# Order of the SyncE queue in two channel attentions, and the place where LayerNorm statistics are taken

**Profile.** One profiled execution on the slowest core, in us unless ns is written; L12 is line 12 of the kernel. 1 busy time (PEld: TensorE's weight loads), 2 busy tenths in 40 slices (PEclk: granted clock), 3 DMA queues, 4 the chain that ended last, 5 costly groups with the idle time before them and its releaser, 6 DMA issues.

```text
span 3006.6 us, 52391 instructions
## 1 busy us (share of the span) xinstructions
PE 2638.4 (88%) x19660; PEld 1604.9 (53%) x19774; DVE 1980.4 (66%) x4370; ACT 1515.6 (50%) x2989; POOL 1028.2 (34%) x1094
## 2 busy tenths in 40 slices
PE   4999897589999999869999999795899974689999
PEld 1555455345555555536666666563676752354556
DVE  7888414799999999765656565456455659754221
ACT  2555312289999999736666666311233335421110
POOL 6220000578888888713323232104111103200000
PEclk9999998899999999979999999796899996789999
DMA  5432000055556655430000000102322310020000
GB/s 124 75 73 52 33 1 20 5 98 115 113 115 117 117 116 110 85 137 1 1 1 1 1 1 1 41 1 47 59 53 55 61 55 4 1 82 1 7 7 15
DMA packets 376540, 150.30 MB, mean 50 GB/s; under 512 B 282688, under 2 KB 370880, under 8 KB 375296
## 3 DMA queue, kind: packets, MB, share of 16 engines
q1 hardware_dynamic: 376288, 146.95, 22.9%
HBM read 58.03 MB, written 15.47 MB: 24 GB/s over the span
## 4 chain that ended last, share of the span: by engine, by line
PE 54%; DVE 24%; DMA 7%; ACT 6%; POOL 3%; issue 3%; SPq 2%; another core or an unknown queue 1%; POOLq 0%; DVEq 0%; ACTq 0%
DVE l_mx L1511 12%; PE psum L990 11%; PE psum L1766 7%; PE psum L1011 7%; ACT l_probs_i L1575 5%; PE psum L301 4%; PE psum L1809 4%; PE psum L1758 4%; PE psum L282 2%; PE psum L1799 2%; PE psum L263 2%; SPq L507 2%; DMA l_max_dram<-l_nmaxt 2%; DVE l_nmax L345 2%; PE psum L1779 1%
## 5 line engine op out<-in xcount | busy, mean ns | idle before, releaser
L1511 DVE TENSOR_REDUCE l_mx<-psum 128x1 f32<-128x512 f32 x1024 | 630.7, 676 | 18.9 <-remote 17.9
L1575 ACT ACTIVATE l_probs_i<-psum,l_mx,l_sq 128x1024 uint8<-128x1024 f32 x512 | 611.5, 1200 | 22.4 <-PE psum L1407 21.4
L1665 POOL CAST l_probs_t<-l_probs_x 128x2048 bf16<-128x2048 uint8 x256 | 484.1, 1892 | 40.9 <-DMA l_probs_x<-l_probs_i 27.2
L415 ACT ACTIVATE l_probs<-psum 128x512 f32<-128x512 f32 (+1 forms) x512 | 250.9, 541 | 374.5 <-PE psum L285 216.6
L345 DVE TENSOR_REDUCE l_nmax<-psum 128x2 f32<-128x512 f32 (+1 forms) x512 | 294.0, 614 | 135.0 <-PE psum L266 107.6
L1420 PEld LDWEIGHTS psum<-l_v_nat,l_probs_t 128*128 128x128 bf16 x4096 | 241.2, 97 | 185.6 <-POOL l_probs_t L1665 10.6
L990 PE MATMUL psum<-l_yT,l_up 128*128 128x512 f32 (+2 forms) x640 | 288.3, 598 | 1.1 <-issue 1.1
L1910 ACT ACTIVATE l_swapped<-psum,l_cols 64x512 f32<-64x512 f32 x256 | 174.9, 683 | 207.5 <-PE psum L1766 204.3
L1420 PE MATMUL psum<-l_v_nat,l_probs_t 128*128 128x16 bf16 x4096 | 245.0, 170 | 7.3 <-POOL l_probs_t L1665 6.8
L1852 DVE SCALAR_TENSOR_TENSOR l_by_cos<-psum,l_cols,l_rope 128x512 f32<-128x512 f32 x128 | 96.1, 751 | 226.2 <-ACT l_swapped L1910 183.0
L263 PE MATMUL psum<-l_k_stack,l_q_stack 96*128 96x256 bf16 (+1 forms) x1024 | 192.8, 273 | 19.2 <-DMA l_k_stack<-l_parts_dram 12.8
(11 more groups left out here) (346 smaller groups left out, 4791.3 us busy)
## 6 DMA issues: line engine op xcount, KB each, us to landing
l_q_stack<-l_parts_dram SPq DMA_DIRECT2D x192, 64.0 KB
l_k_stack<-l_parts_dram SPq DMA_DIRECT2D x192, 64.0 KB
l_probs_x<-l_probs_i SPq DMA_TRANSPOSE x256, 2.8
l_parts_dram<-l_parts0q SPq DMA_DIRECT2D x16, 192.0 KB, 2.0
l_parts_dram<-l_parts0k SPq DMA_DIRECT2D x16, 192.0 KB, 4.4
l_parts_dram<-l_parts1q SPq DMA_DIRECT2D x16, 192.0 KB, 2.0
l_parts_dram<-l_parts1k SPq DMA_DIRECT2D x16, 192.0 KB, 4.6
x_res<-x SPq DMA_DIRECT2D x4, 512.0 KB, 5.8
```

Source lines behind the costliest of these rows:

```text
L1511: e.tensor_reduce(self.mx[:, n % 4, b:b + 1], self.kit.bank(u % MAX_RING), AX.X, ALU.max).then_inc(s.maximum, 1)
L1575: e.activation(self.probs_i[n % RING][:, half * HALF:(half + 1) * HALF], self.kit.bank(3 + 2 * (u % 2), 2), ACT.Exp, bias=self.mx[:, n % 4 ...
L1665: e.tensor_copy(self.probs_t[n % RING].rearrange("p (c two) n -> p c two n", two=2), pairs).then_inc(s.whole, 1)
```

**Old kernel.**

- median of 3 runs: 3014.43 us (3008.18 to 3014.64)
- the profiled execution: 3008.38 us, its span 3006.6 us
- PE busy: 2638.4 us (88%)
- DVE (VectorE) busy: 1980.4 us (66%)
- ACT (ScalarE) busy: 1515.6 us (50%)
- POOL (GpSimd) busy: 1028.2 us (34%)
- chain that ended last: PE 54%, DVE 24%, DMA 7%, ACT 6%, POOL 3%, issue 3%, SPq 2%
- granted TensorE clock, mean: 0.944

**Computes.**

```python
x = x + _L0_xattn_ref(_layernorm(x), ctx_2048, ctx_2048, gamma)      # stage 0: channel attention
x = x + _L0_ffn_ref(_layernorm(x), ...)                              # stage 1
x = x + _L1_xattn_ref(_layernorm(x), ctx_2048, ...)                  # stage 2
x = x + _L1_ffn_ref(_layernorm(x), ...)                              # stage 3: attention, then a mixture
x = x + _L2_xattn_ref(_layernorm(x), ctx_2048, ..., 64)              # stage 4: channel attention in a band
x = x + _L2_ffn_ref(_layernorm(x), ...)                              # stage 5
x = x + _L3_xattn_ref(_layernorm(x), ctx_2048, ctx_2048)             # stage 6
x = x + _L3_ffn_ref(_layernorm(x), ...)                              # stage 7

def _L0_xattn_ref(q, k, v, gamma):      # q, k, v: [B, Dq, L], heads of dq channels
    qk = jnp.einsum('bhdq,bhdl->bhql', qh, kh) * scale
    sm = jax.nn.softmax(qk, axis=-1)
    return gamma * jnp.einsum('bhql,bhdl->bhdq', sm, vh)
```

**Change tried.** In the channel attentions SyncE now stores q and k of a tile at the old place, but reads them into the stacks later (for tiles 2 and up): tile t+2's twelve reads stand between the two halves of tile t's bounce. For tiles 0 and 1 the reads follow the stores at once, after both stores. Apart from stage 0's own LayerNorm and the second one of stage 3, the statistics of a LayerNorm are taken by VectorE in the stage before, one tile behind the tile that it finishes (the last ones at the end). The LayerNorm that follows is one square root over all 16 tiles, one reciprocal, and 16 scalings.

```diff
+class Moments:
+    def tile(self, e, t):
+        k = self.kit
+        e.bn_stats(k.stats[:, t, :], self.src[:, t, :]).then_inc(k.taken, 1)
+        if t > 0:
+            self.complete(e, t - 1)
+        if t == NT - 1:
+            self.complete(e, t)
+            e.wait_ge(k.taken, self.first + 2 * NT)
+            e.tensor_scalar(k.std, k.moments[:, :, 1], EPS_LN, None, ALU.add).then_inc(k.taken, 1)
+    def complete(self, e, t):
+        k = self.kit
+        e.wait_ge(k.taken, self.first + max(1, 2 * t))
+        e.bn_aggr(k.moments[:, t, :], k.stats[:, t, :]).then_inc(k.taken, 1)
...
+class ReadyNorm:
+    def vector(self, e, arrives):
+        k = self.kit
+        e.wait_ge(self.roots, 1)
+        e.reciprocal(k.rstd, k.std).then_inc(self.steps, 1)
+        e.wait_ge(self.steps, 1)
+        for t in range(NT):
+            e.tensor_scalar(self.dst[:, t, :], self.src[:, t, :], k.moments[:, t, 0:1],
+                            k.rstd[:, t:t + 1], ALU.subtract, ALU.mult).then_inc(self.steps, 1)
+    def scalar(self, e):
+        k = self.kit
+        e.wait_ge(k.taken, self.taken)
+        e.activation(k.std, k.std, ACT.Sqrt).then_inc(self.roots, 1)
...
-    def store_and_stack(self, e, t):
+    def store(self, e, t):
+        s = self.s
+        for side in range(2):
+            e.wait_ge(s.split, 8 * t + 4 * (side + 1))
+            e.dma_start(self.parts_dram[side, t].rearrange("a p d -> p a d"), self.parts[t % 2][side]
+                        ).then_inc(self.out_sems(t % 2)[side], DMA)
+
+    def stack(self, e, t):
         s, i = self.s, t % N_STACK
         for side in range(2):
-            out = self.out_sems(t % 2)[side]
-            e.wait_ge(s.split, 8 * t + 4 * (side + 1))
-            e.dma_start(self.parts_dram[side, t].rearrange("a p d -> p a d"), self.parts[t % 2][side]).then_inc(out, DMA)
-            e.wait_ge(out, DMA * (t // 2 + 1))
+            e.wait_ge(self.out_sems(t % 2)[side], DMA * (t // 2 + 1))
             if t < N_STACK:
                 e.wait_ge((s.q_set, s.k_set)[side], t + 1)
             else:
...
         for g in STEPS:
             for kind, t, phase in self.table[g]:
                 if kind == "load" and phase == self.store_phase:
-                    self.store_and_stack(e, t)
+                    self.store(e, t)
+                    if t < 2:
+                        self.stack(e, t)
                 elif kind == "maxima" and phase == 1:
-                    self.bounce_maxima(e, t)
+                    self.maxima_out(e, t)
+                    if t + 2 < NT:
+                        self.stack(e, t + 2)
+                    self.maxima_in(e, t)
...
+        for done in range(max(0, t - 1), t if t < NT - 1 else NT):
+            e.wait_ge(s.x_done, done + 1)
+            self.moments.tile(e, done)
...
-        self.ln = Norm(kit, src, self.y, self.s.steps, self.s.roots)
+        self.ln = ReadyNorm(kit, src, self.y, self.s.steps, self.s.roots)
...
```

More of the change, by code:

```diff
@@ L51, in __init__ @@
         self.ended = ctx.enter_context(nc.semaphore("stage_ended"))
+        self.taken = ctx.enter_context(nc.semaphore("moments_taken"))
+        self.n_moments, self.last_moments = 0, None
         self.stored = ctx.enter_context(nc.semaphore("stored"))
@@ L126, in scalar, with __init__, there, done @@
             e.activation(part, part, ACT.Sqrt).then_inc(self.roots, 1)
+class Moments:
+    STEPS = 2 * NT + 1
+    def __init__(self, kit, src):
+        self.kit, self.src, self.first = kit, src, self.STEPS * kit.n_moments
+        kit.n_moments += 1
+        kit.last_moments = self
+    def tile(self, e, t):
[11 more added lines that the diff above has]
+        e.bn_aggr(k.moments[:, t, :], k.stats[:, t, :]).then_inc(k.taken, 1)
+    def there(self):
+        return self.first + self.STEPS
+class ReadyNorm:
+    def __init__(self, kit, src, dst, steps, roots):
+        self.kit, self.src, self.dst, self.steps, self.roots = kit, src, dst, steps, roots
+        self.taken = kit.last_moments.there()
+    def done(self, t):
+        return t + 2
+    def vector(self, e, arrives):
[10 more added lines that the diff above has]
+        e.activation(k.std, k.std, ACT.Sqrt).then_inc(self.roots, 1)
 def nothing(e, t):
@@ L215, in __init__ @@
         self.y = sbuf(f"{tag}_y", [P, NT, D])
-        self.ln = Norm(kit, kit.x, self.y, self.s.steps, self.s.roots, gain)
+        if gain is not None:
+            self.ln = Norm(kit, kit.x, self.y, self.s.steps, self.s.roots, gain)
+        else:
+            self.ln = ReadyNorm(kit, kit.x, self.y, self.s.steps, self.s.roots)
+        self.moments = Moments(kit, kit.x)
         self.vtm = [sbuf(f"{tag}_vtm{i}", [P, 2, 4, 4, 32]) for i in range(N_VT)]
@@ L509, in store_and_stack, with maxima_out, maxima_in @@
                             ).then_inc(self.stack_sem(t), DMA)
-    def bounce_maxima(self, e, t):
-        s = self.s
-        e.wait_ge(s.side_read, self.use["maxima", t, 1] + 1)
+    def maxima_out(self, e, t):
+        e.wait_ge(self.s.side_read, self.use["maxima", t, 1] + 1)
         e.dma_start(self.max_dram[t].rearrange("a (r q) -> r a q", q=P), self.nmax_t[t % 2]
                     ).then_inc(self.max_out_sem(t), DMA)
+    def maxima_in(self, e, t):
         e.wait_ge(self.max_out_sem(t), DMA * (t // 2 + 1))
@@ L620, in __init__ @@
         super().__init__(kit, ctx, "l4", band, 4, 8, {("load", 0), ("load", 1), ("load", 2), ("maxima", 1),
-                                                      ("close", 5), ("close", 7)}, 1.0)
+                                                      ("close", 5), ("close", 7)}, None)
         self.bd = sbuf("l4_bd", [P, 5, P])
@@ L737, in finish_vector @@
                                    ALU.add, ALU.add).then_inc(s.side_read, 1)
+            for done in range(max(0, t - 1), t if t < NT - 1 else NT):
+                e.wait_ge(s.side_read, self.use["close", done, 7] + 1)
+                self.moments.tile(e, done)
 class Turned:
@@ L1110, in finish_vector @@
         e.tensor_tensor(self.scaled[t % 2], self.kit.bank(6 + t % 2)[:, 0:D], self.ds_row, ALU.mult).then_inc(s.out_read, 1)
+        for done in range(max(0, t - 2), t - 1 if t < NT - 1 else NT):
+            e.wait_ge(s.x_done, done + 1)
+            self.moments.tile(e, done)
     def gpsimd(self, e):
@@ L1155, in finish_vector @@
                                    ALU.mult, ALU.add).then_inc(s.gated, 1)
+        for done in range(max(0, t - 1), t if t < NT - 1 else NT):
+            e.wait_ge(s.gated, 4 * (done + 1))
+            self.moments.tile(e, done)
     def gpsimd(self, e):
@@ L1271, in __init__ @@
         self.aT = [sbuf(f"l2_aT{i}", [P, DC, P]) for i in range(3)]
-        self.ln = Norm(kit, kit.x, self.y, self.s.steps, self.s.roots)
+        self.ln = ReadyNorm(kit, kit.x, self.y, self.s.steps, self.s.roots)
+        self.moments = Moments(kit, kit.x)
         self.ctx_turn = Turned(kit, kit.ctx_nat, self.ctxT, self.s.turns, self.s.copies_a, self.s.copies_v)
@@ L1609, in project_vector @@
             e.tensor_tensor(x, x, kit.bank(4 + t % 4)[:, 0:D], ALU.add).then_inc(s.added, 1)
+            for done in range(max(0, t - 1), t if t < NT - 1 else NT):
+                e.wait_ge(s.added, done + 1)
+                self.moments.tile(e, done)
     def project_scalar(self, e):
@@ L1713, in __init__ @@
         self.oT = [sbuf(f"l3_oT{i}", [P, BANK]) for i in range(2)]
-        self.ln = Norm(kit, kit.x, h3, self.s.steps, self.s.roots)
+        self.ln = ReadyNorm(kit, kit.x, h3, self.s.steps, self.s.roots)
+        self.moments = Moments(kit, h3)
         self.ln1 = Norm(kit, h3, self.y, self.s.steps1, self.s.roots1)
@@ L1880, in out_vector @@
                                 self.kit.bank(6 + i // 2)[:, (i % 2) * D:(i % 2 + 1) * D], ALU.add).then_inc(self.s.added, 1)
+            for t in range(b * TPB, (b + 1) * TPB):
+                e.wait_ge(self.s.added, t + 1)
+                self.moments.tile(e, t)
     def vector(self, e):
@@ L2147, in vector @@
                                        ALU.mult, ALU.add).then_inc(s.added, 1)
+                for done in range(max(0, o - 1), o if o < NT - 1 else NT):
+                    e.wait_ge(s.added, done + 1)
+                    self.moments.tile(e, done)
     def weights_vector(self, e):
```

**Forecast.** LayerNorm and SyncE gains were to nearly cancel against TensorE's waits for the maxima in the channel attentions: 3014 - 22 - 17 + 28 + 20 = 3023 us, given as 3022, range 2968 to 3060.

**Outcome.** Change in run time: +4.0%.

The changed kernel takes 3132.84 us (3128.89 to 3136.66), against 3014.07 us before: a ratio of 1.0399, 95% interval 1.0379 to 1.0418. It is 4% slower. The prediction had 3022 us, and its range ended at 3060.

A forecast was written before the change was run, and what follows sets the result against it.

The forecast's parts named there:

- Gain 22 us: LayerNorms, all stages: 27 us saved by earlier statistics, less some 5 us for work pushed into the stages before.
- 2 to 4 each were forecast: LayerNorms of stages other than 3, 5, 6 and 7: a gain of 2 to 4 us each.
- where 6 were: LayerNorms of stages 5 and 6, where VectorE itself ends last: a gain of 6 us in each.
- 3 to 4 were forecast: Stage 7's LayerNorm: about 3 us to the first scaled tile, transposes at TensorE's pace, so 3 to 4 us go.
- The 5 us set aside for statistics in the stages before: LayerNorms: some 5 us taken off the 27 us gain for the work pushed into earlier stages.
- 10 us gained there and 7 in stage 4: SyncE, start of stage 0 and stage 4: both stores side by side and later reads gain 10 and 7 us.
- at least 4.3 to land, 9.0 to 11 after the copy: Channel attentions: behind twelve reads, 4.7 us until the last half is issued; maxima land 9.0 to 11 us after the copy.
- the 4.33 us: Channel attentions: a transfer right behind six reads lands 4.33 us after its issue, against about 2.1 alone.
- The likely wait of 2 us a tile: Channel attentions: TensorE waits likely 2 us for each of 14 tiles, 28 us in stage 0, 20 added in stage 4.
- the range of 1.5 to 3.5: Channel attentions: TensorE's wait for the maxima, 1.5 to 3.5 us for each of 14 tiles.
- the 7.5 us after which TensorE needs the maxima: Channel attentions: TensorE needs the maxima 7.5 us after the copy of L370.
- The strongest other way: Channel attentions: twelve reads drain as issued, maxima land within about 7 us, no wait, about 2967 us; chance of faster 0.42.

**Why the prediction was wrong.**

The prediction was 3022 us, nearly no change; the kernel takes 3132.84. It saw that the new order of SyncE's queue would make TensorE wait in the channel attentions, and that the LayerNorms would gain. What it had wrong is the size of each wait, and it had no term for the clock behind the wait.

**The main cause.** TensorE needs a tile's row maxima 7.5 us after VectorE has copied them out in stage 0, and 8.4 us after it in stage 4. The maxima take a bounce, a way out to DRAM and a way in to the q stack. The change puts twelve reads of the tile after next between the two, on SyncE's one queue. TensorE can use the maxima only 10.6 to 13.6 us after the copy. In each of the two stages it stands over 7 us for those of the first tile (as it did before) and 3 to 6 us for those of the next 13. With two lines exchanged, so that the reads come behind the way in, and nothing else changed, the kernel takes 2952.33 us in place of 3132.84: 180.5 us for that order alone. Of them 54.6 us are not waiting but the lower clock after it: with useless matmuls in the waits the mean granted clock is 1.00 in place of 0.85 in stage 0 and 0.92 in stage 4 (in one tile it had been 0.50 for 4.2 us behind the wait), and the kernel takes 3078.23 us. The other 126 us are put down to the waits, 4.5 us for each of 28 tiles. That is a difference of runs, but the trace has nearly the same: TensorE's idle time before the turned scores of the 28 tiles sums to 130 us in the changed kernel, and with the two lines exchanged no such wait is over 0.2 us.

**The LayerNorms, "Gain 22 us": right in sum.** A kernel with the LayerNorm half of the change alone, SyncE's program as before, took 2984.2 us against 3013.46, so 29 us less. The parts were off in both directions, so that the sum fits is in part luck. Stages 1 and 2 became 5.5 and 9.0 us shorter, where 2 to 4 each were forecast, and stage 5 only 2.5, where 6 were. Stage 7's LayerNorm became 6 us shorter, where 3 to 4 were forecast, but the stage did not, since the load of its selector, begun with the stage, now ends last. The 5 us set aside for statistics in the stages before were not seen where VectorE is busiest: stage 0 went from 328.3 to 328.9 us.

**The gain from stores side by side and later reads, "10 us gained there and 7 in stage 4" ("there" is the start of stage 0): not in this kernel.** With the reads behind the bounce the first turned scores start at 51.37 us, 8 us earlier than before (59.35). In the changed kernel they start at 59.35 again: the stores side by side let the maxima go out earlier, and the twelve reads held up their return by as much. Even with the reads behind the bounce the two stages gained in other places than forecast: 4 us in stage 0 and 26 us in stage 4, against the LayerNorm half alone.

**The way in, "at least 4.3 to land, 9.0 to 11 after the copy": the step that failed.** The forecast took the 4.33 us that a transfer needed behind six reads, and used them, with little added, behind twelve. (They were those of the way out; the way in behind six reads measured 5.1.) Measured from issue to use of the way in: 2.1 us with no reads ahead in the kernel before, 5.1 us with six, a median of 7.5 us with twelve. SyncE issues six reads in 2.1 us, so the times fit a backlog that grows with each read because issuing is faster than draining; that is worked out from the three figures, not seen directly. The likely wait of 2 us a tile should have been 4.5, and the range of 1.5 to 3.5 did not hold it. A smaller error went the other way: the 7.5 us after which TensorE needs the maxima hold for stage 0 only, and in stage 4 it has 0.9 us more.

**The clock was left out.** No term of the sum had a price for what TensorE does after a wait. The kernel before shows that price mainly at its stage starts, where the clock was 0.50 after idle time (330 to 340 us and 2060 to 2080 us in its windows). It was 55 us of the total.

In the terms of the forecast the runs give: 3014 - 29 (LayerNorms) - 32 (the new order with the bounce whole, against the LayerNorm half alone) + 126 (waits) + 55 (clock) = 3134 us. Each term is a difference between two runs and together they span the whole change, so that the sum closes proves nothing; the 130 us of idle time in the trace are the check on the largest of them.

**The strongest other way** (twelve reads drained as fast as they are issued, 2967 us) did not come about in this kernel. Its number is close to what the same work takes with the maxima's return put ahead of the reads (2952.33 us), but not for its reason.

**What to carry to other kernels.**

A short transfer that an engine is about to wait for goes ahead of bulk transfers that nobody needs yet (2952.33 us here, against 3132.84), or another engine issues it before they pile up (2957.43 us); filling the time of a round trip with bulk work is only free if the backlog it leaves is smaller than the slack of the return. A delay measured behind six transfers was a floor for twelve, not an estimate of it: 5.1 against 7.5 us. And a repeated wait of TensorE is to be priced with the slower stretch behind it: here 4.5 us of wait cost 6.4 us.

**What the runs showed of the hardware that was not expected.**

- A 24 KB transfer on SyncE's queue, used 5.1 us after issue behind six reads of 64 KB, took a median of 7.5 us behind twelve, though the twelve had been issued over 4.3 us.
- The same transfer on ScalarE's queue, issued 1.8 us after the copy while the reads were under way, was in time: 2957.43 us for the kernel, against 3132.84. Issued 3.4 us after the copy, with seven or eight reads issued on SyncE's queue, it took 5.6 us from issue to use, so no run here shows that a queue of its own takes it past the reads.
- A wait of 5.2 us on TensorE was followed by 4.2 us at 0.50; 36 matmuls without use, about 4 us long, in the place of the wait kept 1.00 and made the kernel 54.6 us faster (over all 28 tiles, with 48 shorter ones in each tile of stage 4) while it did more work.
